# Row sums of a head pair in one group behind a value block, and a third score bank

## The diff under test

The score banks become three; the bank of the row sums is dropped. The three row-sum blocks of a head pair become one group of 24 instructions, a new kind ("sums") of small product in `extra_ps`, in slots 10, 18 and 2. The value block moves from unit 1 to unit 2, so that in those slots the sums come directly behind it. Two product slots move by one, ScalarE copies the sums at the start of the next slot, and the steps behind them come a slot earlier. GpSimd's second add of a pair waits for the group instead of for the block.

```diff
-SCORE_BANKS = 2
+SCORE_BANKS = 3
...
-QK_SLOTS = (12, 16, 19)
+QK_SLOTS = (12, 15, 19)
 QK_LATE_SLOTS = (3, 4, 6)
-PROJ_SLOTS = (17, 18, 20, 22)
-
-EXTRA_SLOTS = (*SHIFT_SLOTS, *V_SLOTS, *QK_SLOTS, *QK_LATE_SLOTS, *PROJ_SLOTS)
+PROJ_SLOTS = (16, 17, 20, 22)
+SUMS_SLOTS = {10: 0, 18: 1, 2: 2}
...
-SUMS_TAKEN = TILES + 4
-SUMS_SPREAD = TILES + 5
-INVERTED = TILES + 6
-INV_SPREAD = TILES + 7
-INV_GATHERED = TILES + 8
-DIVIDED = TILES + 11
-MOVED = (23, 22, 22)
-
-COUNT_UNIT, HEADS_UNIT, SUMS_UNIT = 3, 2, 3
+SUMS_SPREAD = TILES + 4
+INVERTED = TILES + 5
+INV_SPREAD = TILES + 6
+INV_GATHERED = TILES + 7
+DIVIDED = TILES + 10
+MOVED = (23, 21, 21)
+
+VALUES_UNIT, HEADS_UNIT = 2, 3
...
-        sums_ps = psum("sums_ps", [P, HALF])
...
+                elif kind == "sums" and part == 0:
+
+                    pe.wait_ge(pairs_added, READY[-1] * (PAIRS * st.summed(i) + i + 1))
+                    for q in range(QUAD_AT, PAIRS_A_HEAD):
+                        for half in range(HALVES):
+                            for a in range(2):
+                                at = D * (2 * half + a)
+                                last = pe.matmul(extra_ps[at:at + D, :], ones[:, 0:D],
+                                                 prob_pairs[:, a, q, HALF * half:HALF * (half + 1)],
+                                                 start=(q == QUAD_AT), stop=(q == PAIRS_A_HEAD - 1))
...
-                        if u == 1:
+                        if u == VALUES_UNIT:
                             if s == 0 and st.tail:
                                 weigh(st.b - 1, 1 - st.parity, SLOTS - 1)
                             elif s > 0 and st.attend:
                                 weigh(st.b, st.parity, s - 1)
                         if u >= 2 and st.extra(s) is not None:
                             fill(st, s, u - 2)
-                        if u == COUNT_UNIT:
-                            for j, par, q in st.due(s, PAIR_COUNTED, PAIR):
-                                count(j, q)
...
+                elif kind == "sums":
+                    k = PAIRS * st.summed(i) + i
+                    if due(k):
+                        act.wait_ge(sums_spread_out, MOVE * k)
+                    nc.scalar.copy(sums_sb[:, :], extra_ps[:, :]).then_inc(extra_freed, 1)
...
-                            if a == 0 and q >= QUAD_AT and due(k):
-
-                                pool.wait_ge(sums_done, COUNTED[-1] * (k - 1) + COUNTED[q])
+                            if a == 0 and q == QUAD_AT and due(k):
+
+                                pool.wait_ge(extra_filled, st.ordinal(s - 1) + 1)
```

More of the change, by code:

```diff
@@ L71 @@
 V_SLOTS = (7, 8, 11, 14)
-QK_SLOTS = (12, 16, 19)
+QK_SLOTS = (12, 15, 19)
 QK_LATE_SLOTS = (3, 4, 6)
-PROJ_SLOTS = (17, 18, 20, 22)
-EXTRA_SLOTS = (*SHIFT_SLOTS, *V_SLOTS, *QK_SLOTS, *QK_LATE_SLOTS, *PROJ_SLOTS)
+PROJ_SLOTS = (16, 17, 20, 22)
+SUMS_SLOTS = {10: 0, 18: 1, 2: 2}
+EXTRA_SLOTS = (*SHIFT_SLOTS, *V_SLOTS, *QK_SLOTS, *QK_LATE_SLOTS, *PROJ_SLOTS, *SUMS_SLOTS)
 assert len(set(EXTRA_SLOTS)) == len(EXTRA_SLOTS)
@@ L82 @@
 PAIR = 2
-PAIR_COUNTED = PAIR + 3
 PAIRS_A_HEAD = TILES // PAIR
@@ L90 @@
 READY = (2, 6, 8, 10)
-COUNTED = (0, 1, 2, 3)
 HEADS_TAKEN = TILES
-SUMS_TAKEN = TILES + 4
-SUMS_SPREAD = TILES + 5
-INVERTED = TILES + 6
-INV_SPREAD = TILES + 7
-INV_GATHERED = TILES + 8
-DIVIDED = TILES + 11
-MOVED = (23, 22, 22)
-COUNT_UNIT, HEADS_UNIT, SUMS_UNIT = 3, 2, 3
+SUMS_SPREAD = TILES + 4
[5 more added lines that the diff above has]
+VALUES_UNIT, HEADS_UNIT = 2, 3
 STATS = 4
@@ L143, in extra @@
             return "proj", PROJ_SLOTS.index(s)
+        if s in SUMS_SLOTS and (self.tail if SUMS_SLOTS[s] == PAIRS - 1 else self.attend):
+            return "sums", SUMS_SLOTS[s]
         return None
@@ L154, in shifted, with summed @@
         return (self.b + 1, 1 - self.parity) if pair == 0 else (self.b, self.parity)
+    def summed(self, pair):
+        return self.b - 1 if pair == PAIRS - 1 else self.b
     def made(self, i):
@@ L306, in group_norm_attention @@
         heads_done = sem("heads_done")
-        sums_done = sem("sums_done")
         heads_taken = sem("heads_taken")
-        sums_taken = sem("sums_taken")
         sums_spread_out = sem("sums_spread_out")
@@ L398, in step @@
                         k = PAIRS * j + p
-                        sp.wait_ge(sums_taken, k + 1)
+                        sp.wait_ge(extra_freed, st.ordinal(s - 2) + 1)
                         sp.dma_start(sums_spread[:, :], sums_sb[0:P:D, :]
@@ L554, in weigh @@
                 last.then_inc(heads_done, 1)
[L556 to L570, removed]
             pe.wait_ge(setup, SETUP)
@@ L600, in take @@
                 kind, i = s > 0 and st.extra(s - 1) or (None, 0)
-                if kind in ("qk", "v"):
+                if kind in ("qk", "v", "sums"):
                     g = st.ordinal(s - 1)
@@ L653, in copy_heads @@
                     nc.scalar.copy(heads_sb[:, (par + p) % 2, :], heads_ps[:, :]).then_inc(heads_taken, 1)
[L655 to L662, removed]
             def between(st, s, u):
@@ L671, in between @@
                     copy_heads(st, s)
-                if u == SUMS_UNIT:
-                    copy_sums(st, s)
                 if st.tail and (s, u) in BIAS_AT:
```

## The computation

```python
def reference(x, L0_conv_qkv_w, L0_conv_proj_w, L0_conv_proj_b):
    ...
        xt = x.reshape(B, C, N).transpose(0, 2, 1)
        qkv = jnp.einsum('bnc,oc->bno', xt, qkv_w)
        qkv = qkv.reshape(B, N, 3, NUM_HEAD, DIM_HEAD).transpose(2, 0, 3, 1, 4)
        q, k, v = (qkv[0], qkv[1], qkv[2])
        attn = jnp.einsum('bhnd,bhmd->bhnm', q, k) * SCALE
        attn = jax.nn.softmax(attn, axis=-1)
        out = jnp.einsum('bhnm,bhmd->bhnd', attn, v)
        out = out.transpose(0, 2, 1, 3).reshape(B, N, C)
        out = jnp.einsum('bnc,oc->bno', out, proj_w) + proj_b
    ...
    x = x + _L0_conv_ref(_gn(x), L0_conv_qkv_w, L0_conv_proj_w, L0_conv_proj_b)
    return x
```

## Where the time went without the edit

| | |
|---|---|
| time, median of 3 | 1676.67 us |
| profiled execution, its time | 1676.28 us |
| profiled execution, its span | 1674.5 us |
| TensorE matmul busy | 1556.8 us, 93% |
| ScalarE busy | 1232.9 us, 74% |
| VectorE busy | 1188.9 us, 71% |
| GpSimd busy | 1321.8 us, 79% |
| mean granted TensorE clock | 0.982 |

### One profiled run, no edit

How to read it: one execution, slowest core, us unless ns; L and a number is a source line. 1 busy time by engine, 2 the same in 40 slices (tenths; PEclk the granted TensorE clock), 3 DMA queues, 4 the chain that set the end, 5 groups by cost and what they waited for, 6 DMA issues and landing times.

```text
span 1674.5 us, 24581 instructions
## 1 busy us (share of the span) xinstructions
PE 1556.8 (93%) x8800; PEld 488.0 (29%) x8800; DVE 1188.9 (71%) x2022; ACT 1232.9 (74%) x2001; POOL 1321.8 (79%) x645
## 2 busy tenths in 40 slices
PE   3389999999999999999999999999999999999982
PEld 1123233232323333232332323232332323233220
DVE  3387878777787877777787777778787777777710
ACT  2138787887869787886968788796978778686770
POOL 3019888888978888888888888897888888788891
PEclk9979999999999999999999999999999999999995
DMA  2304042341515134152504325151513414141112
GB/s 71 57 26 83 15 88 47 75 86 52 103 38 103 27 85 76 52 108 52 95 25 94 57 68 93 52 103 38 98 34 77 83 52 83 52 71 33 46 34 68
DMA packets 86106, 108.87 MB, mean 65 GB/s; under 512 B 38240, under 2 KB 50912, under 8 KB 85984
## 3 DMA queue, kind: packets, MB, share of 16 engines
q1 hardware_dynamic: 85984, 107.30, 30.8%
HBM read 42.98 MB, written 13.15 MB: 34 GB/s over the span
## 4 chain that ended last, share of the span: by engine, by line
PE 80%; ACT 10%; issue 2%; DMA 1%; DVE 1%; SPq 0%; POOL 0%; POOLq 0%; ACTq 0%; DVEq 0%
PE heads_ps L550 21%; PE scores_ps L535 19%; PE max_ps L469 19%; PE sums_ps L567 7%; ACT probs L690 6%; PE extra_ps L518 2%; PE extra_ps L522 2%; PE extra_ps L519 2%; PE extra_ps L520 2%; PE extra_ps L523 2%; ACT heads_sb L653 1%; ACT xhat_b L642 1%; ACT x_res L620 1%; DMA inv_sb<-inv_rows 1%; PE extra_ps L498 0%
## 5 line engine op out<-in xcount | busy, mean ns | idle before, releaser
L844 DVE TENSOR_REDUCE half_max<-max_ps 128x1 f32<-128x512 f32 x1536 | 1005.2, 685 | 336.0 <-PE max_ps L469 321.8
L690 ACT ACTIVATE probs<-scores_ps,exp_scale 128x512 f32<-128x512 f32 x1536 | 994.1, 689 | 310.4 <-PE scores_ps L535 304.5
L743 POOL TENSOR_TENSOR prob_pairs<-probs 128x1024 f32<-128x1024 f32 x384 | 898.6, 2361 | 205.1 <-ACT probs L690 204.2
L469 PE MATMUL max_ps<-k_stack,q_stack 96*128 96x512 f16 x1536 | 593.5, 388 | 22.5 <-DVE half_max L844 13.5
L535 PE MATMUL scores_ps<-q_stack,k_stack 98*128 98x512 f16 x1536 | 586.4, 383 | 24.4 <-ACT probs L690 18.2
L550 PE MATMUL heads_ps<-probs,v_sb 128*32 128x512 f32 x3072 | 409.8, 606 | 0.1
L469 PEld LDWEIGHTS max_ps<-k_stack,q_stack 96*128 96x128 f16 x1536 | 149.7, 98 | 555.5 <-issue 429.6
L749 POOL TENSOR_TENSOR prob_pairs<-prob_pairs 128x1024 f32<-128x1024 f32 x96 | 224.3, 2358 | 0.0
L535 PEld LDWEIGHTS scores_ps<-q_stack,k_stack 98*128 98x128 f16 x1536 | 149.5, 98 | 237.3 <-ACT probs L690 171.3
L567 PE MATMUL sums_ps<-prob_pairs,ones 128*32 128x512 f32 x1152 | 154.3, 608 | 3.2 <-POOL prob_pairs L743 3.2
L550 PEld LDWEIGHTS heads_ps<-probs,v_sb 128*32 128x32 f32 x3072 | 60.5, 108 | 131.7 <-issue 129.9
(11 more groups left out here) (82 smaller groups left out, 940.0 us busy)
## 6 DMA issues: line engine op xcount, KB each, us to landing
q_stack<-qk_hi SPq DMA_DIRECT2D x96, 128.0 KB, 4.2
k_stack<-qk_hi SPq DMA_DIRECT2D x96, 128.0 KB, 5.6
inv_sb<-inv_rows SPq DMA_DIRECT2D x48, 256.0 KB
x_res<-x SPq DMA_DIRECT2D x16, 768.0 KB, 5.5
out<-x_res SPq DMA_DIRECT2D x16, 768.0 KB, 4.6
x_sb<-x SPq DMA_DIRECT2D x16, 512.0 KB, 7.4
x_sb<-x SPq DMA_DIRECT2D x32, 256.0 KB, 8.7
q_stack<-qk_lo SPq DMA_DIRECT2D x48, 128.0 KB, 4.1
```

The costliest lines, as they stand in the source:

```text
L469: pe.matmul(max_ps[:, bank, :], q_stack[0:STACK, par, h, P * tile:P * (tile + 1)], k_stack[0:STACK, par, h, HALF * half:HALF * (half + 1)] ...
L690: nc.scalar.activation(probs[:, a, s % RING, HALF * half:HALF * (half + 1)], scores_ps[:, u_bank(s, u), :], ACT.Exp, scale=exp_scale[:, 0: ...
L743: nc.gpsimd.tensor_tensor(prob_pairs[:, a, q, :], probs[:, a, (s - 1) % RING, :], probs[:, a, s % RING, :], ALU.add).then_inc(pairs_added, 1)
L844: nc.vector.tensor_reduce(half_max[:, a, tile, half:half + 1], max_ps[:, bank, :], AX_X, ALU.max).then_inc(max_read[bank], 1)
```

## Measured

Change in run time: -3.0%.

The changed kernel takes 1626.87 us (median of 4 runs, 1625.32 to 1627.90) against 1676.43 us before: a ratio of 0.9704, 95% interval 0.9688 to 0.9721, 49.6 us less. One of the four runs of a kernel further down (the sums apart) was a slow one, 1801.6 us at a granted clock of 0.845 against 0.978 to 0.981 in the others, and is left out of its time.

A forecast was written before the change was run, and what follows sets the result against it. TensorE was taken to bound the kernel almost everywhere. From 1676.7 us, minus 30 for junctions and 12 for the third bank, plus 2 for the long block and 2 at the end, came 1638.7 us, range 1624 to 1658.

The forecast's parts named there:

- A junction saves 0.21 us, 144 of them 30 us, all on the path.: TensorE, row-sum blocks directly behind a value block: three junctions a pair, 48 pairs, 30 us off, all on the path.
- 94.2 us an image, so 2 us of stalls.: TensorE: 94.2 us an image against about 92.2 counted in pitches; the missing 2 us, about 32 in all, are stalls.
- A third bank takes away somewhat under half of that: 12 us.: Score banks, three instead of two: remove somewhat under half of the about 32 us of TensorE stalls, 12 us.
- 2 us for the long block.: Long block of about 3.7 us empties the score banks; three buffered exponentials and ScalarE's catching up limit the loss to 2 us.
- 2 us at the end: Kernel's end: three blocks instead of one behind the last GpSimd add, perhaps at half clock, cost 2 us more.
- The strongest way to slower: the burst starves ScalarE, 1733 us.: ScalarE and VectorE do not recover from the 3.7 us block: 1.8 us a pair, 86 us, ending at 1733 us.
- GpSimd could likewise become the limit.: GpSimd, 79% busy, could become the limit once images shorten; no size or separate chance given.

The follow-up runs named there:

- the sums apart: Changed kernel with each of the three row-sum blocks of a pair alone again, three banks and value block in unit 2 kept: 1649.6 us, ratio 0.9837.

## Review

### Why the prediction was right, and where its terms missed

The forecast was 1638.7 us, between 1624 and 1658, faster with a chance of 0.92; it came to 1626.87 us. The direction and the two mechanisms that it named, cheaper neighbours on TensorE and fewer stalls behind ScalarE, were right. The size was short by 12 us, and two terms of the sum were far off in opposite directions, so that the time fell into the range in part by luck: with the third bank's term at its measured size and the other as forecast, the sum would have been 1612 us.

**The main cause.** TensorE is the limit, and the change shortens its image from 95.94 to 92.31 us in two ways. Row-sum blocks that follow a value block and each other cost 0.70 us less a pair of heads, 2.1 us an image. A third score bank lets TensorE go on while ScalarE is behind: the stalls ahead of score matmuls fall from 3.45 to 0.68 us an image, of which other, new stalls take 1.2 back. Neither is worth as much without the other and without the value block's move to the unit just ahead of the sums, unit 2 of the four in a slot (times against the kernel before, measured beside each):

| kernel | time, us | against before |
|---|---|---|
| grouping, two banks, value block in unit 1 | 1687.1 | 12 more |
| third bank, sums apart, value block in unit 1 | 1655.5 | 19 less |
| third bank, grouping, value block in unit 1 | 1651.6 | 25 less |
| third bank, sums apart, value block in unit 2 | 1649.6 | 27 less |
| grouping, two banks, value block in unit 2 | 1862.0 | 185 more |
| all three (the changed kernel) | 1626.9 | 50 less |

With three banks, grouping is worth 22 us where the value block stands in unit 2, and about 5 where it stands in unit 1 (with one junction less a pair, and with the copy of the heads a unit later than it could be). Why the place matters was not taken apart further; the stalls ahead of the value block are 1.1 to 1.4 us an image in unit 1 with three banks and 0.12 in unit 2.

**"A junction saves 0.21 us, 144 of them 30 us, all on the path."** The price held: 0.23 us a junction, 33 us in all, counted from TensorE's starts. "All on the path" did not. Taking the blocks apart again cost only 22 us of time, since the stalls sank with it from 2.3 to 1.5 us an image. Those ahead of scores stayed; those that sank were between value blocks and value products (see the long block below).

**"94.2 us an image, so 2 us of stalls."** This step failed. I divided the distance between the first and the last copy of the sums by 47 pairs. That mixes in the first image (92.0 us) and the last (82.3 us, without max matmuls for a next image). An image in the middle took 95.94 us, so the stalls were 3.8 us, some 54 us in the 14 middle images alone and not 32 in all. The distance of the same event in two middle images shows it.

**"A third bank takes away somewhat under half of that: 12 us."** In the changed kernel 2.8 us an image went, four fifths of the stalls ahead of scores, 39 us over the 14 middle images. Net of the new stalls of the next term it is 1.5 us an image, 22 us, against a net 10 in the forecast: that is the 12 us by which it was too cautious. What else was off, at the two ends and in the junctions, nearly cancels. By itself, with the sums apart and the value block in unit 1, the bank brought 19 us.

**"2 us for the long block."** Too low. New stalls of 1.2 us an image came in: 0.88 between value blocks and value products, the rest elsewhere. Most of the 0.88 comes from VectorE waiting for the transfer of the sums. Since the copy moved to an earlier slot, that transfer is queued behind the load of an image (1 MB) and six transfers of 128 KB into the stacks of q and k. With the reciprocal a slot later the 0.88 fell to 0.23, but the stalls ahead of scores rose by 0.6 and the time was 1631.4 us: GpSimd then divided the heads late, and ScalarE stood 15 times (19.2 us, 6.3 of them at once at the end) at their copy, where it had stood once. So the late transfer causes these stalls, and starting its reader later only moves the wait; what an earlier transfer would bring was not run.

**"2 us at the end", for three blocks behind the last add, perhaps at half clock.** The stretch behind the last score grew by 3.6 us, but the blocks account for the smaller part. They ran in 4.12 us where one lone block had taken 1.93, partly at the lower level of 1.2 GHz (the granted clock was 0.54 in the mean from 1580 to 1625 us, and 0.55 from 1630 to 1675 before). Before, ScalarE's copy of the sums stood behind other work, so it comes only 0.8 us later than it did, 12.2 us after the last score where it was 11.4. The other 2.8 us lie between that copy and the last division: the two transfers that bring the reciprocals back are issued 3.0 us later after the reciprocal than before (2.31 + 3.75 us where it was 1.35 + 1.70), and land 0.2 us faster. The last image took 4.4 us more besides, 3.6 of which is one wait of a score for the transfer of the shifted maxima.

**"The strongest way to slower: the burst starves ScalarE, 1733 us."** The forecast had it at 1.8 us a pair, 5.4 an image. With three banks it did not happen: ScalarE idles 1.15 us at a burst and catches up. With two banks and the value block in unit 1 it happened in part: ScalarE idles 1.84 us at a burst, the stalls ahead of scores rose by 1.5 us an image, and that ate what the junctions saved. The 14 middle images came out 1.9 us longer, and the 12 us of the 1687.1 lie mostly in the last image and behind it. With two banks and the value block in unit 2 the kernel took 1862.0 us; there value block and product together put 1.97 us between two scores of most slots. The third bank is what pays for the longer gaps.

**"GpSimd could likewise become the limit."** It did not: TensorE waited for GpSimd's added pairs once, for 5.8 us, at the very end.

### What to carry to other kernels

Count an engine's cost by the distance of its starts, in repeats from the middle of the run, and set it against the sum of the known pitches: the difference is stall that a busy share of 93% hides, and it says what another buffer can bring at most. Putting like blocks together on TensorE and giving its consumer one more bank belong together, since the first lengthens the gaps that the second bridges. By itself the first brought nothing in the middle images and cost 12 us in all, the second saved 19. Both together saved 25 with the value block in its old place and 50 with it directly ahead of the sums: where the block in between stands counts as much as the other two. A wait taken away on an engine with slack (the reciprocal's) need not shorten anything; look where it goes.

### What the runs showed of the hardware

- TensorE pays to change between 128-column f16 matmuls and blocks of 32-column f32 matmuls. A block starts 0.309 us after the matmul before it instead of 0.218, and the matmul behind it comes 1.00 us after its start, where another such block comes after 0.88 (value block to sums) or 0.85 (sums to sums, (2.69 - 1.00) / 2). That is 0.21 to 0.24 us for a round trip. The Trainium skill, TensorEngine Tiling (Array Packing), Key Properties, says that changing the tiling mode drains TensorE; these distances agree with it. The two kinds of matmul here differ in data type as well, and no run parts the two.
- In a TensorE-bound kernel whose scores ScalarE reads out of banks, one bank fewer (two instead of three) turned a 1627 us kernel into one of 1862 us, with TensorE idle for ScalarE and ScalarE idle for TensorE by turns in each slot: 17.4 us of stalls an image.
- A transfer of 8 KB (128 partitions of 16 f32) took 11 us from issue (796.19) to the end of the wait for it (807.24). Ahead of it the same queue held a load of 1 MB, issued from 790.74 us, and six transfers of 128 KB.
